# A four-layer sequence model in three interleaved streams on one core: a new written-out order of the streams' steps, with orders of its own for the passes with two streams

**Profile.** One profiled execution on the slowest core, in us unless ns is written; L12 is line 12 of the kernel. 1 busy time (PEld: TensorE's weight loads), 2 busy tenths in 40 slices (PEclk: granted clock), 3 DMA queues, 4 the chain that ended last, 5 costly groups with the idle time before them and its releaser, 6 DMA issues. The chain is left out here.

```text
span 3065.6 us, 42852 instructions
## 1 busy us (share of the span) xinstructions
PE 2069.4 (68%) x13457; PEld 1422.5 (46%) x13457; DVE 1719.4 (56%) x4319; ACT 1144.4 (37%) x2744; POOL 658.3 (21%) x904
## 2 busy tenths in 40 slices
PE   3530757487956796588857796569748795569483
PEld 3330433355544563456444564447435554345352
DVE  2346636565774667465765677456756577452132
ACT  0320323254533462255434453336325452234251
POOL 2015012400251113400250014210350025200101
PEclk9775875698868895699778895789679886787695
DMA  6120040405041222304040413222140504111402
GB/s 172 44 67 4 7 126 0 113 1 126 22 119 38 69 65 75 97 12 121 26 138 9 101 32 104 68 52 81 43 130 1 126 21 117 37 22 29 139 1 58
DMA packets 263744, 200.39 MB, mean 65 GB/s; under 512 B 28708, under 2 KB 236964, under 8 KB 262980
## 3 DMA queue, kind: packets, MB, share of 16 engines
q1 hardware_dynamic: 257348, 184.77, 22.4%
q0 software_dynamic: 6144, 12.60, 1.4%
HBM read 151.18 MB, written 35.49 MB: 61 GB/s over the span
## 5 line engine op out<-in xcount | busy, mean ns | idle before, releaser
L1573 DVE TENSOR_REDUCE mid_room<-ps 128x2 f32<-128x512 f32 x256 | 164.0, 686 | 152.8 <-PE ps L911 149.9
L1168 ACT ACTIVATE late_room<-ps 128x384 f32<-128x384 f32 x256 | 125.6, 491 | 286.3 <-PE ps L849 283.4
L1214 ACT ACTIVATE mid_room<-ps 128x512 f32<-128x512 f32 x256 | 152.3, 598 | 142.1 <-PE ps L924 137.3
L1180 ACT ACTIVATE late_room<-ps,late_neg_max 128x128 f32<-128x128 f32 (+1 forms) x512 | 186.6, 419 | 46.7 <-DVE late_neg_max L1550 42.5
L1015 PE MATMUL ps<-mid_pool 128*128 128x128 f32 x544 | 123.7, 365 | 84.0 <-DMA mid_pool<-moe_small 50.9
L911 PE MATMUL ps<-mid_pool 48*128 48x256 bf16 x512 | 67.3, 296 | 146.3 <-DMA mid_pool<-mid_room 134.3
L924 PE MATMUL ps<-max_rows,of_unit 96*128 96x256 bf16 x512 | 164.6, 322 | 0.0
L1729 DVE TENSOR_TENSOR early_pool<-ps,early_pool 128x1024 f32<-128x1024 f32 x128 | 150.8, 1219 | 23.5 <-ACT early_pool L1270 16.3
L922 PE MATMUL ps<-mid_pool 48*128 48x256 bf16 x512 | 162.4, 317 | 0.5 <-ACT mid_room L1214 0.5
L839 PE MATMUL ps<-late_aT,heads_T 128*128 128x256 f32 x512 | 158.5, 392 | 0.0
L1252 ACT ACTIVATE mid_room<-ps,mid_pool 128x128 f32<-128x128 f32 x272 | 84.9, 364 | 181.5 <-PE ps L1015 181.2
(11 more groups left out here) (378 smaller groups left out, 5300.9 us busy)
## 6 DMA issues: line engine op xcount, KB each, us to landing
mid_pool<-in_m_w_dram SPq DMA_DIRECT2D x272, 128.0 KB, 2.1
early_pool<-m_folded_w SPq DMA_DIRECT2D x88, 256.0 KB, 3.2
early_pool<-in_m_w_dram SPq DMA_DIRECT2D x88, 256.0 KB, 3.2
mid_pool<-mid_room SPq DMA_DIRECT2D x192, 64.0 KB
heads_T<-in_m_w_dram SPq DMA_DIRECT2D x176, 64.0 KB
mid_pool<-moe_small SPq DMA_DIRECT2D x136, 65.0 KB, 1.9
mid_room<-moe_sorted_in SPq DMA_DIRECT2D x32, 256.0 KB, 3.0
moe_sorted_out<-mid_room SPq DMA_DIRECT2D x32, 256.0 KB
```

Source lines behind the costliest of these rows:

```text
L1168: act.activation(probs_T[s][:, k % (2 * QUAD), :], ps[:, s.last_bank, 0:3 * P], ACT.Copy)\
L1180: ins = act.activation(probs[s][:, n % RING, qt, 0:w], ps[:, bank, qt * P:qt * P + w], ACT.Exp, bias=neg_max[s][:, n % RING, qt:qt + 1])
L1214: act.activation(probs_T[s][:, n % (2 * QUAD), :], ps[:, B + slots.index(("unit", n)) % S_BANKS, :], ACT.Exp)\
L1573: dve.tensor_reduce(all_max[:, :, n], ps[:, B + n % S_BANKS, :].rearrange("p (q k) -> p q k", q=2), AX.X, ALU.max, negate=True).then_inc(s ...
```

**Old kernel.**

| what | value |
| --- | --- |
| median of 3 runs | 3064.21 us (3063.6 to 3069.54) |
| the profiled execution | 3066.79 us |
| its span, first to last instruction | 3065.6 us |
| mean granted TensorE clock | 0.781 of full speed |
| PE, DVE, ACT, POOL busy | 68%, 56%, 37%, 21% of the span |

**Reference program.**

```python
x = x + attention(layernorm(x))
x = x + experts(layernorm(x))      # layer 1: x = x + mx(layernorm(x))
```

**Modification.** One string per set of streams takes the place of the one string. That for all three streams holds the same 308 letters in another order; those for EARLY with MID (227 letters) and for MID with LATE (196) are no longer what is left of the long one. A pass with one stream takes its steps in sequence, as before. No instruction is added, removed or altered; the number of steps of each stream is the same.

```diff
-BODY_ORDER = (
-    "LELLEMEMEEELMEEEEMEELEMEMEEMELELMELEMELEMEELELMEMMLMELLMEELEMLMEMLMELMEELEMEEMLEMLMLMMELEEMELMEM"
-    "LMELELMEMELMELMLELMELMLMELELMEMLEELLLMMLLEMMEEELLEMELEMLEMEMELMEEMLMMLEEMMMELMLEEMLMMELMLEMMLMLE"
-    "MLELMMEMMLMELLLMMMEMMMEMEELMLMLLLMMLMLMELMMLEMEMEEMEMEMLELMEEMELMEMMMEMEMELMEMMEMEEEEEELMEMEMMEM"
-    "EMMLEMLEMLMMLLLMMMEM"
-)
+ORDERS = {
+    "EM": (
+        "EMEEMEMEMEMEEMMEMEEMEEMEEMEMMMEMEEMEEMEMEEEMEEMEEEEEEEMEEMEMMEMMMMEEEMEEEMEEMMEMEMEMMEMEMMMMEMEM"
+        "EEMMMMEEEMMMMMEMMMMEMEMEMMEEMMEEEMMMEMMMEEMMEMEEEMMMEEMEEMMMMEMMEMMEEMMMEEEEMEEEEEMMMMEMEMMMEEME"
+        "MEMEMEMMEEEEEMMEEMEEMMMEMMMMMEEEMMM"
+    ),
+    "ML": (
+        "MLMMLMMLMMLMLLMLMLLMMMMLMLLMMLLMLLLMLLMLLLLLLMMLMLMMMLLMMLMMLMMLMLMLMLMMMMMLLMLMLMMLMLMLMLMMLMLM"
+        "LMLMLMMLMLMLLMLMLMMLMLLMMLMMLMMMMLMMMMMLMMLLMLMLLMLMLLMMLMMMMMMMLMMLMLMMMLMMMMLMMMLMMMMMLMLLLMMM"
+        "MLMM"
+    ),
+    "EML": (
+        "MLMLMLMEEEMLEMEMLEMMEELELEEMLEEMEEMLELEMMMEEMELELMLELMELEMLMELEMLEEEELLEEEELEMEMLMLLEMLMEMLMEELE"
+        "EEMLELMEMLEMLEMLMEMELMELMEMEMMMEMLELLMLEEMMLLLLMEELELMELMLMELEMELMLEMLEMLLMEMLEMMEMLMMLEELMMELEM"
+        "MLLMMMELMMEMELMMMEMEMEMMMLELMMELLMLEMLMMELMMEEMMEEEEELELMEMMMLEMMMEEMEMEMEMEMEEMEEEMLEMEEMEMLLME"
+        "EMLMELMMLLLMMEELMMMM"
+    ),
+}
@@ take_steps
-            letters = [s.name[0].upper() for s in streams]
-            for k in [letters.index(c) for c in BODY_ORDER if c in letters]:
-                next(programs[k])
+            letters = "".join(s.name[0].upper() for s in streams)
+            order = ORDERS[letters] if len(streams) > 1 else letters * len(WEIGHTS[streams[0]])
+            for letter in order:
+                next(programs[letters.index(letter)])
```

More of the change, by code:

```diff
@@ L182 @@
 }
-BODY_ORDER = (
-    "LELLEMEMEEELMEEEEMEELEMEMEEMELELMELEMELEMEELELMEMMLMELLMEELEMLMEMLMELMEELEMEEMLEMLMLMMELEEMELMEM"
-    "LMELELMEMELMELMLELMELMLMELELMEMLEELLLMMLLEMMEEELLEMELEMLEMEMELMEEMLMMLEEMMMELMLEEMLMMELMLEMMLMLE"
-    "MLELMMEMMLMELLLMMMEMMMEMEELMLMLLLMMLMLMELMMLEMEMEEMEMEMLELMEEMELMEMMMEMEMELMEMMEMEEEEEELMEMEMMEM"
-    "EMMLEMLEMLMMLLLMMMEM"
-)
+ORDERS = {
[10 more added lines that the diff above has]
+    "EML": (
+        "MLMLMLMEEEMLEMEMLEEMLELELEEMLEEMEEMLELEMMMEEMELELMLELMELEMLMELEMLEEEELLEEEELEMEMLMLLEMLMEMLMEELE"
+        "EEMLELMEMLEMLEMLMEMELMELMEMEMMMEMLELLMLEEMMLLLLMEELELMELMLMELEMELMLEMLEMLLMEMLEMMEMLMMLEELMMELEM"
[3 more added lines that the diff above has]
+}
 def sequence_model(nc, a, out):
```

**Predicted.** No engine was full; the bound was how three streams' waits fall on five in-order queues. EML 90, EM 22 and ML 12 sum to 124 us off 3066.8, so 2942.8, forecast as 2940 us; range 2890 to 3015.

**Effect.** Faster: a run takes 1.2% less time than it did.

| | before | after |
| --- | --- | --- |
| median | 3066.64 us of 4 runs (3063.6 to 3069.54) | 3035.07 us of 4 runs (3017.27 to 3037.53) |
| profiled execution, its span | 3066.79, 3065.6 us | 3033.68, 3032.5 us |

The ratio is 0.9879, with a 95% interval of 0.9851 to 0.9907: the new orders are 1.2% faster, where 4.0% was forecast. The direction was right; the size lies outside the range. Lines behind `take_steps` have numbers 13 higher in the kernel after (L911 is L924 there, L1699 is L1712).

What follows compares the result with a forecast made beforehand.

Steps and rivals of the forecast that it cites:

- What must cover the wait: Work reordered between lora's k and first maxima must cover 23.7 us (EML) or 22.7 us (ML) of stacking DMAs.
- EM, 22 us: EM pass: less waiting for stacks, moe0's gather, lora's back, moe2's gather and input; 29.5 less 7.5 for overlap, bounds 8 and 32.
- ML, 12 us: ML pass: 14 from the wait and 1 at the start, less up to 3 for moe2's quads; bounds 4 and 18.
- EML, 15 us each, 90 in all: Six EML passes: wait, clock and start make 17.8 us, less 3; bounds 5 and 20 per pass.
- I take off 3 for that, which is a choice and not a row: EML: 3 us deducted because work that used to cover the transfer (projections, mx) must stand elsewhere.
- The 13.2 us of the wait: EML, before the first maxima: 13.2 of the 14.7 us in which PE and DVE are both idle would go.
- the input's wait: Start of an EML pass: DVE waits 2.90 us for the input; 2.5 us of it would be gained.
- The prediction's own sign of being wrong: Wait gone but passes as long, with new idle time ahead of diff's steps on DVE or moe2's blocks on PE.
- The clock, 2.1 us per pass: EML, behind the wait: 4.2 us of PE's work at 1.2 GHz would take 2.1 us at 2.4 GHz.
- the gain at the wait is paid back behind it: Rival: units moved ahead are missing later; EML gives 5, EM 10, ML 5, 45 us in all, 3020; chance 0.16.
- slower: Rival: diff's second and third tile stand 12 places later, 13 us per pass; 31 us slower, 3095; chance 0.07.

Runs made afterwards that it cites:

- head_new: Kernel after, with only the first 124 letters of the EML string new and the rest from the old string; 2979.05 us, ratio 0.9709 to before.
- middle_old: Kernel after, with letters 124 to 245 of the EML string taken from the old one; 2984.37 us, ratio 0.9698 to before.
- late_ahead: EM and ML new; EML the old string with wide units 7 to 12 moved ahead of the first maxima; 3037.16 us, ratio 0.9889 to before.
- until_gather: EM and ML new; EML the new string's first 141 letters, then the old order; 3011.44 us, ratio 0.9764 to before.
- until_third: EM and ML new; EML the new string's first 214 letters, then the old order; 3035.63 us, ratio 0.9853 to before.
- b10_between: Kernel after, with moe0's block 10 in EML moved between the step that turns lora's maxima and their split; 3010.71 us, ratio 0.9781 to before.
- comb_old: Kernel after, with letters 124 to 143 of EML as before the change, then the new order; 2998.36 us, ratio 0.9739 to before.
- u0_comb: u0_behind, with moe0's combination and diff's norm and projection also moved earlier relative to LATE; 3069.90 us, ratio 0.9967 to before.
- early_first: head_new, with EML letters from 190 on rewritten so that EARLY's diff steps come earlier; 3021.49 us, ratio 0.9830 to before.
- pad_diff: head_new, with the clamp of the scores done twice on DVE in each diff tile; 3011.71 us, ratio 0.9793 to before.
- pad_max: head_new, with every eighth of lora's maxima reductions done twice on DVE; 2975.68 us, ratio 0.9677 to before.
- u0_behind: Kernel after, with lora units 0 to 2 in EML moved behind the step after moe0's gather; 3037.16 us, ratio 0.9879 to before.
- keep_warm: head_new, with two idle matmuls of 256 columns added to each lora unit on PE; 2961.43 us, ratio 0.9646 to before.
- after_warm: Kernel after, with the idle matmuls of keep_warm in lora's units; 3045.15 us, ratio 0.9866 to before.

**Why the prediction was right or wrong.**

**The event that decides.** Each trace gives the time of the same events from the start of the pass. Means of the six EML passes, in us (the first maxima are DVE's first reduction, L1586; PE's scores for it begin at 105.6 before and at 95.4 after):

| | first maxima | moe0's gather | combination | diff's first products | its 4th tile | pass | pass less 4th tile |
| --- | --- | --- | --- | --- | --- | --- | --- |
| before | 106.2 | 165.6 | 172.4 | 181.7 | 270.9 | 336.8 | 65.9 |
| after | 99.0 | 160.9 | 170.8 | 184.0 | 271.3 | 337.0 | 65.7 |
| head_new | 99.1 | 156.1 | 162.8 | 172.1 | 261.5 | 327.7 | 66.2 |
| middle_old | 98.9 | 156.2 | 162.9 | 172.2 | 261.3 | 328.8 | 67.5 |
| late_ahead | 106.5 | 166.4 | 173.0 | 182.3 | 271.4 | 337.2 | 65.8 |
| until_gather | 99.3 | 162.3 | 169.4 | 179.1 | 269.7 | 335.5 | 65.8 |
| until_third | 99.1 | 160.2 | 170.4 | 183.6 | 271.3 | 337.0 | 65.7 |
| b10_between | 99.0 | 158.0 | 168.6 | 181.8 | 268.0 | 333.5 | 65.5 |
| comb_old | 98.9 | 157.6 | 164.4 | 182.9 | 266.8 | 332.4 | 65.6 |
| u0_comb | 98.9 | 158.5 | 170.3 | 189.8 | 276.7 | 342.1 | 65.4 |

The pass ends 65 to 68 us after diff's fourth tile begins (its first L1742), whatever stands ahead of it and whatever PE's busy time is. Early_first, where MID came last, is the exception (91.5). The tile is a mark, though, and not the only one. PE's first matmul for moe2's quads (L1017), two to four letters behind it in the strings of before and after, comes 64.2 to 66.2 us ahead of the end in the other nineteen kernels and 63.0 in early_first. So what stays the same is the run of both streams from about letter 246 on, and an order is worth what it does for the time at which that run can begin. That EARLY's chain of gather, combination and tiles sets this time is what pad_diff and pad_max show in head_new's order; for the others it is inferred from the table. My expectations for the last runs used the first products for it, which is looser: comb_old has them at 182.9 where 173 to 176 was expected, and still a pass of 332.4. In after the first maxima are 7.2 us earlier than before (PE's scores for them 10.2), the gather 4.7, the combination 1.6, diff's first products 2.3 us **later**, the fourth tile 0.4 later. In head_new the 7.1 us at the maxima become 9.4 at the fourth tile.

How the lead is lost can be read in DVE's timelines of the fifth EML pass, from lora's split of the maxima to diff. After (pass starts at 1934.6):

```profile
2086.27 0.42 DVE L1601 TENSOR_TENSOR max_rows<-mid_room,max_rows 32x256 bf16<-32x256 f32 x1
2091.57 0.29 DVE L1704 TENSOR_TENSOR early_room<-ps,early_pool 128x128 f32<-128x128 f32 x1 [4.88 <-PE ps L1040]
...
2096.82 0.29 DVE L1704 TENSOR_TENSOR early_room<-ps,early_pool 128x128 f32<-128x128 f32 x1 [1.73 <-PE ps L1040]
...
2109.33 1.13 DVE L1712 SCALAR_TENSOR_TENSOR early_x<-early_zz,early_gate,early_x 128x128 f32<-128x128 f32 x4
2112.91 0.29 DVE L1562 TENSOR_REDUCE late_neg_max<-ps 128x1 f32<-128x128 f32 x1 [2.45 <-PE ps L854]
2113.12 0.41 DVE L1563 TENSOR_REDUCE late_neg_max<-ps 128x1 f32<-128x256 f32 x1
2113.45 0.86 DVE L1464 BATCH_NORM_STATS2 early_stats<-early_x 128x6 f32<-128x128 f32 x4
```

And head_new (pass starts at 1913.3):

```profile
2062.81 0.42 DVE L1601 TENSOR_TENSOR max_rows<-mid_room,max_rows 32x256 bf16<-32x256 f32 x1
2063.26 0.29 DVE L1704 TENSOR_TENSOR early_room<-ps,early_pool 128x128 f32<-128x128 f32 x1
...
2065.55 0.29 DVE L1704 TENSOR_TENSOR early_room<-ps,early_pool 128x128 f32<-128x128 f32 x1 [0.61 <-PE ps L1040]
...
2074.88 1.13 DVE L1712 SCALAR_TENSOR_TENSOR early_x<-early_zz,early_gate,early_x 128x128 f32<-128x128 f32 x4
2076.04 0.87 DVE L1464 BATCH_NORM_STATS2 early_stats<-early_x 128x6 f32<-128x128 f32 x4
```

From the split to moe0's last block (the second L1704) are 10.55 us in after and 2.74 in head_new. The cause stands in PE's timeline of after. PE's wait for the split that DVE is making stands in MID's split step itself (`pe.wait_ge(sig("max_split"), 1)`), not in a unit. The new string puts this step right behind the one that turns the maxima, so PE has nothing to do in between, and lora's unit 0 and moe0's block 10 wait alike. Block 10 then takes 1.91 us for what took 1.06 seven us before:

```profile
2082.60 1.06 PE L1040 MATMUL ps<-early_pool,early_room 128*128 128x128 f32 x8
...
2086.74 0.39 PE L935 MATMUL ps<-mid_pool 48*128 48x256 bf16 x1 [2.52 <-DVE max_rows L1601]
...
2089.61 1.91 PE L1040 MATMUL ps<-early_pool,early_room 128*128 128x128 f32 x8
```

In u0_behind unit 0 no longer stands ahead of block 10, yet the pause is the same, now ahead of the block (PE, fifth EML pass, which starts at 1937.9). The two repairs left the cause in place:

```profile
2089.09 1.77 PE L1028 MATMUL ps<-early_room,early_pool 128*128 128x128 f32 x8 [2.53 <-DVE max_rows L1601]
```

Windows of the trace of after just ahead of the pause and behind it:

```profile
2078.00:2084.00 6.00, 6.00 (x71) 4.75 (x69) 3.73 (x8) 3.78 (x12) 0.00 (x0) 1.00 0.59 183
2087.00:2096.00 9.00, 9.00 (x39) 7.17 (x39) 0.91 (x3) 3.22 (x9) 0.00 (x0) 0.50 0.00 0
```

And the same stretch in b10_between, DVE's timeline and a window:

```profile
2081.12 0.42 DVE L1601 TENSOR_TENSOR max_rows<-mid_room,max_rows 32x256 bf16<-32x256 f32 x1
2081.56 0.29 DVE L1704 TENSOR_TENSOR early_room<-ps,early_pool 128x128 f32<-128x128 f32 x1
...
2085.46 0.29 DVE L1704 TENSOR_TENSOR early_room<-ps,early_pool 128x128 f32<-128x128 f32 x1 [0.60 <-PE ps L1040]
```

```profile
2081.80:2090.80 9.00, 9.00 (x74) 6.44 (x73) 2.84 (x10) 5.51 (x13) 2.12 (x3) 1.00 0.11 31
```

Ahead of the pause the granted clock is 1.00, behind it 0.50 for 9 us, in which PE gets through 39 matmuls instead of 74. This pass is the worst of after's six: in three of them the clock stays at 1.00 there, and the mean is 0.85. Over all traces: with the pause, the clock in the 9 us behind the split is below 1.00 in 29 of 42 EML passes (seven kernels); without it, in none of 78 (thirteen). So the clock does have its part, at this place: the pause costs 2.5 us, and up to 4.5 more where PE runs at half speed for 9 us, 1.3 on the mean of after's passes (9 x 0.15). Together that is 3.8 us, an estimate, beside the 3.5 us per pass that b10_between gained.

Behind the gather the second loss follows. Gather to combination is 9.9 us in after and 6.8 in head_new, since more lora and wide units stand between. Then a wide unit's maximum stands between the combination and diff's statistics on DVE, and its scores stand on PE behind lora units (the 2.45 us above): combination to statistics is 4.12 us there and 1.16 in head_new. These are waits of 2 to 5 us in which the other engine is mostly busy, so they hardly show as joint idle time.

**Step by step.**

- *What must cover the wait*: right in every pass, as shown. The 23.7 us that it took for the transfer were not a fixed time: in the second and third EML pass before, PE started 19.2 and 18.8 us after SP's first issue, and in all six after 19.2 to 19.7. Why the fifth took longer is not shown.
- *EM, 22 us*: measured 19.1, of 26.6 us by which the joint idle time fell (49.3 to 22.7). Two of its waits went, the one for lora's back and the one of the transposes; the one for moe0's gather stayed on DVE, 9.14 us against 9.01 in the earlier trace rows, and so did that for the input, 4.48 against 4.42 in the earlier trace rows:

```profile
304.92 0.87 DVE L1464 BATCH_NORM_STATS2 early_stats<-early_x 128x6 f32<-128x128 f32 x4 [4.48 <-DMA early_x<-in_x_dram]
...
448.14 1.14 DVE L1712 SCALAR_TENSOR_TENSOR early_x<-early_zz,early_gate,early_x 128x128 f32<-128x128 f32 x4 [9.14 <-DMA early_zz<-moe_sorted_out,early_slot_no]
```

- *ML, 12 us*: measured 16.5, although moe2's quads now wait longer than the 9.36 us of the earlier trace rows, as the prediction had priced:

```profile
2817.79 1.97 PE L1017 MATMUL ps<-ident,mid_room 128*128 128x128 f32 x8 [14.70 <-DMA mid_room<-moe_sorted_in]
```

- *EML, 15 us each, 90 in all*: **this step failed**, measured 0. Its sentence was: "I take off 3 for that, which is a choice and not a row." The 13.2 us of the wait are joint idle time and did go, and the input's wait too. (The 14.7 us they were taken from are those of the fifth pass; over the six passes it was 8.6 to 14.7 and 12.8 on average, a small error of size.) But joint idle time is a gain for the pass only if the chain that ends last moves with it. The prediction asked which wait is largest, not when diff would start. Of its 15 us, 7.2 reached the maxima on DVE, and letters 124 to 214 of the new string spent them before diff's fourth tile: PE's pause at the split step and the later combination. The prediction's own sign of being wrong, the wait gone but the passes as long, is what EML shows.
- *The clock, 2.1 us per pass*: wrong in sign. The granted mean stayed at 0.781, and PE worked 20 us longer at 1.2 GHz per EML pass, a part of it behind the new pause. By the rule of the Trainium skill that the prediction weighed ("TensorE: Matmul & The Clock Gate", section "Part 4: PE-mode transpose") these 2.1 us would have been lost as well; the run can't tell that apart, as the whole term was lost. The slice that the prediction held against the rule says little: it has 19 transposes among 175 matmuls.
- *The rivals*: "the gain at the wait is paid back behind it" is what happened, in EML alone, and more fully than its 5 us per pass. It was given 0.16. The evidence for it stood in the earlier trace rows: PE is busy for 20.00 of 20 us behind the wait, and diff needs 19.7 us per tile. The mechanism of "slower" was seen too: diff's first products are 2.3 us late in EML. But the fourth tile is late by only 0.4, as the text said against it. (By the strings, the second and third tile stood at places 176 and 216 before and moe2's first block at 260, not at 178, 215 and 262; that moves nothing in the argument.)

Why EM and ML kept their gain was not tested. My reading is that the third stream is missing there, so PE has more free time (190 of 289.5 us busy in EM) and work that is put back finds room.

**What to carry to other kernels.**

Joint idle time says where something can be won, not what. Before a sum is made, find the chain that ends the pass and ask of each move what it does to the last long part of that chain; here one event stood 65 to 68 us ahead of the end in every kernel but one. In the one exception another stream's event did, so look at the last chain of each stream. Between a step that hands work to another engine and the step that waits for its result should stand an independent block: that was one letter and 1.0%. And look where the wait itself stands in the program: two repairs moved the unit behind it, and the pause stayed. And test a searched order in pieces: spliced where both have taken the same steps, the new head with the old rest was worth 2.9% where the whole was worth 1.2%. The fastest kernel of this study is keep_warm, 2961.43 us against 3035.07 of the change.

**What the runs showed of the hardware.**

A pause of 2.52 us, with PE busy for 6.00 of 6 us ahead of it, was followed by half the clock over 9 us (above); in 13 of the 42 passes with this pause the clock stayed at 1.00. The granted clock also fell where TensorE had no gap. After, fifth EML pass, windows of 20 us, one among moe0's blocks and two in the second half:

```profile
2054.60:2074.60 20.00, 20.00 (x178) 16.50 (x177) 11.93 (x28) 12.58 (x40) 0.00 (x0) 1.00 0.50 143
...
2134.60:2154.60 20.00, 20.00 (x116) 8.16 (x117) 14.62 (x39) 9.46 (x17) 3.23 (x6) 0.59 0.04 11
2154.60:2174.60 20.00, 17.12 (x84) 7.52 (x76) 13.07 (x24) 4.73 (x9) 6.32 (x8) 0.50 0.27 79
```

PE is busy for 20.00 of 20 us in the first two, at 1.00 and at 0.59. The second lies in lora's units. The idle matmuls put into each of these units raised the mean clock of the execution from 0.780 to 0.816 (keep_warm) and from 0.781 to 0.802 (after_warm), and with it, from head_new to keep_warm, the two matmuls of lora's scores (L935 and L937 in head_new) fell from 321 and 325 ns each to 284 and 287. From PE's groups by line, head_new and then keep_warm:

```profile
L937 PE MATMUL ps<-max_rows,of_unit 96*128 96x256 bf16 x512 | 166.6, 325 | 0.0
```

```profile
L939 PE MATMUL ps<-max_rows,of_unit 96*128 96x256 bf16 x512 | 147.2, 287 | 0.0
```

That PE can be given 512 more matmuls and be busy for less time in all (2073.4 us against 2101.5) was not expected; that it hardly moves the end of the program fits the chain above: keep_warm's gain is 3 us per pass.
